# A spiking mixture-of-experts kernel: stages in another order, and tile halves of the squares added on GpSimd

### Which function is being tuned?

```python
def moe(x):                      # x: 32 images of 1024 tokens, C = 192; E = 4 experts, 48 hidden each
    probs = softmax(x @ router_w.T + router_b)
    topk_w, topk_idx = top_k(probs, 2)
    combine = sum(one_hot(topk_idx, 4) * (topk_w / (sum(topk_w) + 1e-8))[..., None])
    h = gelu(einsum('bsc,ehc->bseh', x, fc1_w) + fc1_b)
    return einsum('bseh,ech->bsc', h * combine[..., None], fc2_w) + combine @ fc2_b

def lif(x):                      # leading axis: the 32 images, in order
    def step(v, xt):
        v = v + (xt - v) / 2
        s = (v - 1 >= 0)
        return v * (1 - s), s
    return scan(step, 0, x)

def spiking(x):
    return lif(lif(x @ W1.T + b1) @ W2.T + b2)       # 192 -> 768 -> 192

# gn: group norm with 32 groups over all tokens of an image
x = x + moe(gn(x))
x = x + spiking(gn(x))
```

### Which lines change?

Three things are changed. (1) The order of stages: the tanh of the router goes from slot 4 to slot 6 on ScalarE, and the expert weights on VectorE from slots 4 and 5 to slot 7; GpSimd runs mix and the first norm's root ahead of the second norm's root, and the sums over tiles last; the second norm's sums, scales and normalization move to later slots, normalization to slot 1 of the next iteration. (2) The spiking update of an image is done in slot 0 over all six blocks at once, not in two halves, and the other spiking pieces move with it. (3) GpSimd also adds the tile halves of the squares, so VectorE reduces 384 elements per partition once; the sums go through one product with `ones`, not two. The tail of the kept tile is transposed onto both halves of the partitions by one more transpose, so its operations run between equal partitions.

```diff
-HIGH_AT, LOW_AT = (-1, 7), (-1, 8)
-LIF1_AT = ((0, 1), (0, 3), (0, 4))
-CHAIN_AT = (((0, 4), (0, 7)), ((0, 6), (1, 0)))
-LIF2_AT = ((1, 0), (1, 4))
-SECOND_AT = ((1, 1), (1, 6))
+HIGH_AT, LOW_AT = (0, 1), (0, 2)
+LIF1_AT = ((0, 4), (0, 6), (0, 8))
+CHAIN_AT = ((1, 0), (2, 0))
+LIF2_AT = ((1, 2), (2, 2))
+SECOND_AT = ((1, 3), (2, 3))
...
 def gn2_slots(i, images):
-    return (4, 4, 7) if i < images else (5, 5, 7) if i == images else (0, 2, 3)
+    return (5, 7, 8) if i < images else (3, 5, 5) if i == images else (0, 0, 2)
+
+def normalized_at(i, slot, images):
+    if i <= images and slot == 1:
+        return i - 3
+    return {(images, 7): images - 2, (images + 1, 3): images - 1}.get((i, slot), -1)
...
TensorE
-            def group_norm2(t):
+            def group_norm2(t, turned):
                 pe.wait_ge(sums_ready, t + 1)
-                pe.wait_ge(x1T_ready, t + 1)
-                for h in range(2):
-                    last = nc.tensor.matmul(misc_ps[:, 0:2 * GROUPS], ones[:],
-                                            sums2[:, h, :, :].rearrange("p k g -> p (k g)"), start=h == 0, stop=h == 1)
-                last.then_inc(gn2_done, 1)
+                pe.wait_ge(x1T_ready, turned)
+                nc.tensor.matmul(misc_ps[:, 0:2 * GROUPS], ones[:], sums2[:].rearrange("p k g -> p (k g)"),
+                                 start=True, stop=True).then_inc(gn2_done, 1)
...
                 nc.tensor.transpose(misc_ps[:, 0:P], x1[:, 0, 0:P], ident[:])
+                nc.tensor.transpose(misc_ps[:, P:2 * P], x1[:, 0, C - P:C], ident[:])
                 nc.tensor.transpose(misc_ps[0:TAIL, P:2 * P], x1[:, 0, P:C], ident[:]).then_inc(x1T_written, 1)
...
-                        if slot == 7:
-                            own_transposes(t)
+                        if slot == 6:
+                            own_transposes(t, t - 1 if t < T - 1 else t)
...
ScalarE
             def squares_of(t, h):
                 act.wait_ge(x1_ready, PAIRS * t + 2 * h + 2)
-                act.wait_ge(sums_ready, t)
+                act.wait_ge(halves_ready, t)
...
-                    if slot == 4 and 0 <= i < T:
+                    if slot == 6 and 0 <= i < T:
                         act.wait_ge(shifted, i + 1)
                         nc.scalar.activation(tanh[:], shift[:], ACT.Tanh, scale=0.5).then_inc(tanh_ready, 1)
...
-                    if slot == gn2_slots(i, T)[2] and 0 <= i - 2 < T:
-                        normalize_own(i - 2)
+                    if normalized_at(i, slot, T) >= 0:
+                        normalize_own(normalized_at(i, slot, T))
...
VectorE
-            def sums_of_squares(t, h):
-                dve.wait_ge(squared, 2 * t + h + 1)
+            def sums_over_tiles(t):
+                dve.wait_ge(halves_ready, t + 1)
                 dve.wait_ge(gn2_done, t)
-                tiles = slice(PAIRS * h, PAIRS * h + PAIRS)
-                nc.vector.tensor_reduce(sums2[:, h, 1, :], squares[:, tiles, :].rearrange("p j (g c) -> p g j c", g=GROUPS),
+                nc.vector.tensor_reduce(sums2[:, 1, :], square_halves[:, 0:2, :].rearrange("p j (g c) -> p g j c", g=GROUPS),
                                         AX.XY, ALU.add)
-
-            def sums_of_values(t):
-                dve.wait_ge(halves_ready, t + 1)
-                nc.vector.tensor_reduce(sums2[:, 0, 0, :], halves[:, 0:2, :].rearrange("p j (g c) -> p g j c", g=GROUPS),
+                nc.vector.tensor_reduce(sums2[:, 0, :], halves[:, 0:2, :].rearrange("p j (g c) -> p g j c", g=GROUPS),
                                         AX.XY, ALU.add).then_inc(sums_ready, 1)
...
-            def chain_potentials(q, h, n):
+            def chain_potentials(q, begin, end, n):
...
-                blocks = slice(HALF_M * h, HALF_M * h + HALF_M)
+                blocks = slice(HALF_M * begin, HALF_M * end)
...
                 for slot in range(SLOTS):
...
                     if slot >= 5 and added:
                         residual(t, slot - 5)
-                    if slot == 0 and summed:
-                        sums_of_squares(s, 1)
-                        sums_of_values(s)
...
+                    if slot == 4 and route:
+                        compare_logits(i)
+                        shift_logits()
+                        ranks()
+                    if slot == sums_slot and summed:
+                        sums_over_tiles(s)
+                    if slot == 6 and norm:
+                        read_groups1(i + 2)
+                        minus_means1(i + 2)
+                    if slot == 7 and route:
+                        exp_denominators(i)
+                        exp_reciprocals()
+                        exponentials()
+                        top_experts()
+                        sums_of_all()
+                        sums_of_top()
+                        denominators()
+                        reciprocals()
+                        expert_weights(i)
...
GpSimd
-                nc.gpsimd.tensor_tensor(halves[:, 0:2, :], halves[:, 0:2, :], halves[:, 2:4, :], ALU.add)\
-                    .then_inc(halves_ready, 1)
+                nc.gpsimd.tensor_tensor(halves[:, 0:2, :], halves[:, 0:2, :], halves[:, 2:4, :], ALU.add)
+                for h in range(2):
+                    pool.wait_ge(squared, 2 * t + h + 1)
+                    nc.gpsimd.tensor_tensor(square_halves[:, 2 * h:2 * h + 2, :], squares[:, PAIRS * h:PAIRS * h + 2, :],
+                                            squares[:, PAIRS * h + 2:PAIRS * h + 4, :], ALU.add)
+                fence()
+                nc.gpsimd.tensor_tensor(square_halves[:, 0:2, :], square_halves[:, 0:2, :], square_halves[:, 2:4, :],
+                                        ALU.add).then_inc(halves_ready, 1)
 
             for i in range(-2, ITERATIONS):
+                if 0 <= i < T:
+                    mix(i)
+                if i + 2 < T:
+                    inverse_root1(i + 2)
                 if 0 <= i - 2 < T:
                     inverse_root2(i - 2)
-                if 0 <= i < T:
-                    mix(i)
                 if 0 <= i - 1 < T:
                     sums_of_tiles(i - 1)
-                if i + 2 < T:
-                    inverse_root1(i + 2)
                 if i in (1, 2):
                     weights_low(i - 1)
```

More of the change, by code:

```diff
@@ L37, in blocks_per_unit @@
     return min(half, 4 // count)
-HIGH_AT, LOW_AT = (-1, 7), (-1, 8)
-LIF1_AT = ((0, 1), (0, 3), (0, 4))
-CHAIN_AT = (((0, 4), (0, 7)), ((0, 6), (1, 0)))
-LIF2_AT = ((1, 0), (1, 4))
-SECOND_AT = ((1, 1), (1, 6))
+HIGH_AT, LOW_AT = (0, 1), (0, 2)
[3 more added lines that the diff above has]
+SECOND_AT = ((1, 3), (2, 3))
 LAST_PLACES = (
-    dict(high=(-1, 7), low=(-1, 8), lif1=((0, 4), (0, 5), (0, 6)), chain=(((0, 6), (1, 1)), ((0, 7), (1, 1))),
+    dict(high=(0, 1), low=(0, 2), lif1=((0, 4), (0, 5), (0, 6)), chain=(((0, 6), (1, 1)), ((0, 7), (1, 1))),
          lif2=((0, 8), (1, 2)), second=((1, 0), (1, 4))),
@@ L66, in put @@
         plan[kind].setdefault((at + place[0], place[1]), []).append(piece)
-    usual = dict(high=HIGH_AT, low=LOW_AT, lif1=LIF1_AT, chain=CHAIN_AT, lif2=LIF2_AT, second=SECOND_AT)
+    usual = dict(high=HIGH_AT, low=LOW_AT, lif1=LIF1_AT, lif2=LIF2_AT, second=SECOND_AT)
     for q, (first, count) in enumerate(groups):
@@ L77, in lif_plan @@
         for n in range(count):
-            for h in range(2):
-                put("chain", at, places["chain"][h][n], (q, h, n))
+            if from_last < 0:
+                put("chain", at, CHAIN_AT[n], (q, 0, 2, n))
+            else:
+                for h in range(2):
+                    put("chain", at, places["chain"][h][n], (q, h, h + 1, n))
             put("lif2", at, places["lif2"][n], (q, n))
@@ L174, in spiking_moe_kernel @@
         halves = sb("halves", [P, TILES // 2, C])
-        sums2 = sb("sums2", [P, 2, 2, GROUPS])
+        square_halves = sb("square_halves", [P, TILES // 2, C])
+        sums2 = sb("sums2", [P, 2, GROUPS])
         picked2 = sb("picked2", [P, 2, 2, GROUPS])
@@ L186, in spiking_moe_kernel @@
         x1T_main = [sb(f"x1T_main{r}", [P, LONGEST, P]) for r in range(T_RING)]
-        x1T_tail = [sb(f"x1T_tail{r}", [TAIL, LONGEST, P]) for r in range(T_RING)]
+        x1T_tail = [sb(f"x1T_tail{r}", [P, LONGEST, P]) for r in range(T_RING)]
         x1n_hi = sb("x1n_hi", [P, LONGEST * P], F32R)
@@ L382, in fc2, with own_transposes @@
                 last.then_inc(fc2_done, 1)
-            def group_norm2(t):
+            def group_norm2(t, turned):
                 pe.wait_ge(sums_ready, t + 1)
-                pe.wait_ge(x1T_ready, t + 1)
-                for h in range(2):
-                    last = nc.tensor.matmul(misc_ps[:, 0:2 * GROUPS], ones[:],
-                                            sums2[:, h, :, :].rearrange("p k g -> p (k g)"), start=h == 0, stop=h == 1)
-                last.then_inc(gn2_done, 1)
-            def own_transposes(t):
+                pe.wait_ge(x1T_ready, turned)
```

(79 more changed lines are left out.)

2 lines of the change are left out of this document (1 added, 1 removed).

### Where does the old version spend its time?

How to read it: one execution, slowest core, us unless ns; L and a number is a source line. 1 busy time by engine, 2 the same in 40 slices (tenths; PEclk the granted TensorE clock), 3 DMA queues, 4 the chain that set the end, 5 groups by cost and what they waited for, 6 DMA issues and landing times.

```text
span 601.0 us, 12033 instructions; the slowest of 8 cores (593.2 to 601.0 us)
## 1 busy us (share of the span) xinstructions
PE 558.7 (93%) x3614; PEld 535.9 (89%) x3614; DVE 546.2 (91%) x1863; ACT 367.3 (61%) x976; POOL 310.6 (52%) x492
## 2 busy tenths in 40 slices
PE   6779999999999999999989999999999999999985
PEld 6779998998989899898989899898989989899884
DVE  7558899999999999999999999999999999979875
ACT  2547764756767475766657476666747666675621
POOL 1337753666545355664535566554546665455410
PEclk8979999999999999999999999999999999999968
DMA  8913333333133343413333342323434331121000
GB/s 203 244 49 107 106 105 107 119 106 94 36 97 118 105 121 105 117 51 79 100 105 119 106 118 71 85 72 105 120 106 119 93 94 42 52 67 61 7 8 20
DMA packets 15739, 56.15 MB, mean 93 GB/s; under 512 B 2743, under 2 KB 8252, under 8 KB 12604
## 3 DMA queue, kind: packets, MB, share of 16 engines
q1 hardware_dynamic: 15676, 55.40, 32.4%
HBM read 52.25 MB, written 3.15 MB: 92 GB/s over the span
## 4 chain that ended last, share of the span: by engine, by line
issue 39%; POOL 35%; POOLq 13%; PE 5%; SPq 3%; DMA 2%; DVE 2%; ACT 0%; DVEq 0%; ACTq 0%
POOL mixed L978 21%; POOLq L942 13%; POOL halves L989 6%; POOL halves L992 5%; DMA xT<-x_cols 2%; PE f_ps L424 2%; SPq L310 2%; POOL shift L964 1%; POOL shift L956 1%; PE lif_ps L439 1%; PE t_ps L447 1%; SPq L299 0%; POOL w_parts L972 0%; SPq L289 0%; DVE bn L636 0%
## 5 line engine op out<-in xcount | busy, mean ns | idle before, releaser
L978 POOL TENSOR_TENSOR mixed<-gelu,mixed 128x192 f32<-128x192 f32 x256 | 136.6, 566 | 15.7 <-DVE mixed L788 15.3
L339 PE MATMUL f_ps<-fc_w,xT 96*128 96x196 f32 x512 | 128.9, 332 | 9.2 <-ACT gelu L510 7.2
L379 PE MATMUL f_ps<-fc_main,hT_main 128*128 128x192 f32 x512 | 130.6, 336 | 3.2 <-DVE x L801 2.9
L962 POOL TENSOR_TENSOR rstd<-var,minus_half 128x2 f32<-128x2 f32 x32 | 27.6, 864 | 202.0 <-DVE var L718 202.0
L341 PE MATMUL f_ps<-fc_w,xT 97*128 97x196 f32 x512 | 126.9, 328 | 0.0
L380 PE MATMUL f_ps<-fc_tail,hT_tail 68*128 68x192 f32 x512 | 126.4, 328 | 0.0
L339 PEld LDWEIGHTS f_ps<-fc_w,xT 96*128 96x128 f32 x512 | 89.4, 190 | 14.4 <-ACT gelu L510 12.1
L379 PEld LDWEIGHTS f_ps<-fc_main,hT_main 128*128 128x128 f32 x512 | 85.5, 191 | 6.9 <-issue 6.1
L380 PEld LDWEIGHTS f_ps<-fc_tail,hT_tail 68*128 68x128 f32 x512 | 91.6, 192 | 0.0
L341 PEld LDWEIGHTS f_ps<-fc_w,xT 97*128 97x128 f32 x512 | 91.0, 189 | 0.0
L636 DVE BATCH_NORM_STATS2 bn<-xT 96x6 f32<-96x512 f32 x128 | 79.8, 675 | 7.4 <-DMA xT<-x_cols 7.4
(11 more groups left out here) (108 smaller groups left out, 1166.6 us busy)
## 6 DMA issues: line engine op xcount, KB each, us to landing
xT<-x_cols SPq DMA_DIRECT2D x32, 768.0 KB, 7.4
xs<-x_rows SPq DMA_DIRECT2D x32, 768.0 KB, 4.7
out<-result SPq DMA_DIRECT2D x32, 96.0 KB, 4.3
w_raw<-w_t SPq DMA_DIRECT2D x1, 576.0 KB
u<-w_t SPq DMA_DIRECT2D x1, 384.0 KB
u<-w_t SPq DMA_DIRECT2D x2, 192.0 KB
fc_w<-fc_cat SPq DMA_DIRECT2D x2, 73.5 KB
fc_main<-fc_rows SPq DMA_DIRECT2D x1, 96.0 KB
```

Of the source, the lines that this page charges most:

```text
L339: nc.tensor.matmul(f1_out[p % 2][:, a, :], cols[0:CUT, 0, tile], fc1_w[0:CUT, 0, :], start=True, stop=False)
L379: nc.tensor.matmul(f2_out[p % 2][:, a, :], hT_main[:, tile], fc2_main[:], start=True, stop=False)
L978: last = nc.gpsimd.tensor_tensor(mixed[i % 2][:, j, 0:C].rearrange("p (e u) -> p e u", e=E), gelu[i % 2][:, j, :].rearrange("p (e u) -> p ...
```

### How long did it take before?

| | before |
|---|---|
| median of 3 runs | 601.62 us |
| the profiled execution: span of the slowest core | 601.0 us (8 cores: 593.2 to 601.0) |
| TensorE (PE) busy | 558.7 us (93%) |
| VectorE (DVE) busy | 546.2 us (91%) |
| ScalarE (ACT) busy | 367.3 us (61%) |
| GpSimd (POOL) busy | 310.6 us (52%) |
| from 300 to 360 us: TensorE, VectorE, ScalarE, GpSimd busy | 56.97, 58.31, 37.31, 31.90 of 60 us |
| GpSimd waiting for the second norm's variance (L718), 240 to 440 us | 79.1 us in 12 waits |
| one residual sum (L801) | 548 ns, x128 |
| one reduction of the squares (L682), 768 elements per partition | 944 ns, x64 |
| subtraction of the tail (L726), between unlike partitions | 1130 ns |
| granted TensorE clock, mean of the span | 0.976 |

### What was expected?

TensorE and VectorE were taken to share the limit at 17.28 us per image; a GpSimd loop of about 18.6 us adds 1.3 us for each of 30 turns, so 601.6 + 39 = 641 us, 8 in 10 between 618 and 662.

### Faster or slower?

New time over old: 1.244, so slower.

The changed kernel takes 750.25 us (median of 4 runs, 745.48 to 778.37), beside 601.32 us of the kernel before on the same chip: a ratio of 1.244, 95% interval 1.239 to 1.249. It is slower by 149 us. The forecast was 641 us with a range up to 662.

What follows compares the result with a forecast made beforehand.

Steps and rivals of the forecast that it cites:

- the direction: Whole kernel: slower at chance 0.82, faster 0.14, within 0.2% 0.04; the faster case was about 580 us.
- What bounds the kernel before: Steady part, 17.28 us per image: TensorE (96% busy) and VectorE (97%) share the limit; GpSimd about 55% busy.
- What the change takes away: VectorE, per image: one pass over 384 elements, not two over 768, plus smaller savings; some 2 us less.
- the merged update: VectorE's spiking updates: merging them, with the aligned tail subtraction, saves some tenths of a us per image.
- The saving forecast for the tail subtraction: VectorE's tail: aligned subtraction, together with the merged spiking updates, saves some tenths of a us per image.
- The closed loop over GpSimd: Slot 5 residual waits for GpSimd's sums, mix for weights behind that residual: 18.6 against 17.28 us, 39 us over 30 turns.
- the 13.2 forecast: GpSimd's part of the loop per image: mix 3.98 us, two root pairs 1.0 each, two sets of additions 3.6 each.

### Why the prediction had the direction, and the wrong cause and size

**The main cause.** The change takes 750 us instead of 601 because TensorE and VectorE now wait for each other in turn, above all at the spiking layer's pieces. The change bunches that layer's work into VectorE's first slots (the update in slot 0, the split in slot 2, the second sums in slot 3) and puts its two products into TensorE's queue in slots 2 and 4, ahead of the `fc2` that VectorE's residual needs. Two runs show it. With these places alone put into the kernel before, it took 683.8 us against 602.4: 81 us, and 75 us of TensorE's waits in that run are for the update (64) and the second sums (11). In the changed kernel, with the three pieces of the first product moved from slots 4, 6 and 8 to 5, 7 and 8, so that the first of them stands behind the first `fc2` piece, and nothing else changed, it took 691.6 us: 59 us of the 149 came back. The places are not the whole of it. TensorE's waits at the first product are 40.4 us in the changed kernel and 11.4 with the places alone, so the other parts lengthen them: the second root now behind mix, and VectorE's operations held by GpSimd's additions, make up about 2.4 us of a wait of 3.9, an estimate from the rows above.

**What bounds the kernel before: right.** Both engines were nearly full (TensorE 96%, VectorE 97% in the steady part), so a wait on either has little slack to go into. The prediction read this, and then looked for the change's effect on GpSimd alone.

**What the change takes away: half right.** The second pass over the squares is gone. But VectorE was not relieved: its busy time rose from 546.2 to 586.5 us, although the reductions of the squares fell from 59.1 to 17.4, so all its other work takes 82 us more. The places and the merged update are not what raised it: with them alone it was 520.3. Operations that read two tiles from SBUF were held while GpSimd ran: the comparison of the logits rose from 182 to 423 ns in the mean, the carry of the second sums from 346 to 712. The saving forecast for the tail subtraction between equal partitions did not come at all (1.13 us before, 1.12 after, at full size), because partitions were not what made it slow (below).

**The closed loop over GpSimd: the step that failed.** The prediction said that the next residual waits for GpSimd's tile sums, that mix waits for the late weights behind that residual, and that this loop of 18.6 us sets the period. The dependency exists, GpSimd's part is 13.8 us (411.24 to 425.02) against the 13.2 forecast, and in the short iterations, 19.16 us, the loop does close. VectorE reached its residual at 425.38, 0.36 us after GpSimd's last addition. It did not idle there (over the whole run it idled for GpSimd's sums ahead of a residual once, 1.0 us), but three of its operations just before, 1.16, 0.90 and 0.98 us long where they take 0.34, 0.18 and 0.16 elsewhere, were held beside those additions. Yet these iterations are not where most of the time went. In the long ones, 25.44 us, GpSimd had finished at 399.67 and the residual started at 403.49, so the loop stands open by 3.8 us, and VectorE's wait of 2.4 us is for TensorE's `fc2`. By an estimate from the two lengths against 17.28 us, 15 short iterations cost 28 us and 15 long ones 122. Opening the loop gave nothing back: with the expert weights back in slot 4 the kernel took 749 us, and with the three additions taken off GpSimd and two reductions given to VectorE it took 760 us; GpSimd's additions then ended 3.5 to 4.9 us before the residual. Each of these edits also brought a cost of its own, so the loop's share of the short iterations is not priced. The direction was right by luck as much as by insight: the path that it was argued from carries about a fifth of the loss at most.

**The spiking places: the term that was left out.** The prediction counted the merged update as some tenths saved and did not ask what stands behind its neighbours in TensorE's queue. The long iterations, 25.44 us, are what followed: TensorE idles 3.9 us in slot 4, VectorE then 2.4 us ahead of the first residual. Added to the forecast, the 1.9 us per image of TensorE's wait (3.9 in every second iteration) would still have left it about 50 us too low.

**The clock: a term not seen.** After a wait of 3.9 us TensorE's granted clock was 0.52 for 2 us, where it had been 1.00. The mean granted clock of the slowest core fell from 0.976 to 0.930, and TensorE was busy 36.8 us longer with 32 instructions fewer. The waits (111 us more) and this together are 148 us, the whole of the loss on TensorE.

**What stays open.** With the first product later, 691.6 us, there are still some 89 us over the kernel before, and no run shows which part holds them. In its trace the image takes 19.9 us: VectorE is busy 17.6 us of it (16.7 before), waits 1.4 us for `fc2`, and TensorE waits 0.9 us for the update and 0.85 us for ScalarE's copy. Which of these is worth what was not separated, nor whether GpSimd's additions, which end 0.7 to 1.4 us before the residual there and hold VectorE's operations, set that length. The change without its spiking places, with these pieces in their old slots, was not run. Attempts to put the places back within the changed kernel made new waits instead: whole updates between the residuals took 755 us, and the old halved places shifted by two slots took 784 us, as there the first product in slot 3 waits 4.5 us for the second root, which the change puts behind mix. Weights back in slot 4 took 24 us off that one. The parts depend on each other, so the shares of the 149 us don't add up from single runs.

### What carries over to other kernels?

Where two engines are both nearly full and run a fixed order, ask of every moved piece what stands behind it in its engine's queue, and who waits for that. A wait at a side product in front of the main one can be paid on both engines: here 3.9 us on TensorE and then 2.4 us on VectorE. Before believing a closed loop computed from durations, look at the point where it closes, in each kind of iteration. If there is slack, as the 3.8 us in the long iterations here, another path sets the time. If nobody idles, it can still be closed, by operations that take longer than elsewhere. And moving a piece later or earlier by one slot is a cheap test: here the first product in slots 5 and 7 instead of 4 and 6 was worth 59 us.

### What did the runs show of the hardware?

In these rows, small operations of VectorE with two SBUF inputs were held until GpSimd's running addition ended. The timeline of the kernel after:

```profile
421.66 2.19 POOL L984 TENSOR_TENSOR square_halves<-squares 128x384 f32<-128x384 f32 x2
...
423.01 0.90 DVE L741 TENSOR_TENSOR beats<-logits 128x24 f32<-128x24 f32 x1
...
423.99 1.03 POOL L987 TENSOR_TENSOR square_halves<-square_halves 128x384 f32<-128x384 f32 x1
...
424.08 0.98 DVE L741 TENSOR_TENSOR beats<-logits 128x8 f32<-128x8 f32 x1
...
425.38 0.56 DVE L805 TENSOR_TENSOR x<-f_ps,xs 128x384 f32<-128x384 f32 x1
```

The comparison that started at 423.01 ended at 423.91, when GpSimd's additions ended (423.85), and the next one at 425.06, when the following addition did (425.02); at 400.18 and 400.53 us, with GpSimd idle, the same two take 0.18 and 0.16 us. The Trainium skill, "SBUF — State Buffer", section "Who interferes with whom", says that a VectorE instruction with two SBUF inputs contends with a GpSimd instruction that reads SBUF, and that the ports they share are an exclusive lock. By that rule a held operation ends when GpSimd's does, and the trace agrees to within 0.1 us.

The same fits the tail subtraction. It took 1.13 us in the kernel before and 1.12 in the one after, with GpSimd adding beside it (at 283.49 us before, GpSimd's additions from 283.02 to 285.49; at 395.48 us after, one from 395.33 to 396.32). In the kernel before with the new places alone it ran between the same unlike partitions, and took 0.42 us in all 14 cases from 81 to 597 us; at the one at 398.8 us GpSimd stood idle from 395.7 to 405.4. So the unlike partitions, which the change took away, had cost nothing that shows; the rest came from its neighbour.
